# The last batch's stacked queries and keys in the ring of tiles, its fourth layer due sooner

### Which function is being tuned?

```python
x = _layernorm(x + _L0_gnn_ref(x, adj, adj[None], ...))   # 8 heads, leaky-relu scores, prior
x = _layernorm(x + _L1_gnn_ref(x, adj, ...))              # 1 head, leaky-relu scores
x = _layernorm(x + _L2_gnn_ref(x, adj, ...))              # softmax inside chunks of 128 neighbours
x = _layernorm(x + _L3_gnn_ref(x, adj, ...))

def _L3_gnn_ref(x, adj, wq, bq, wk, bk, wv, bv, wo, bo):   # the fourth layer, H = 4, HD = 32
    q, k, v = ...                                          # x @ w.T + b, split into heads
    scores = jnp.einsum('bhnd,bhmd->bhnm', q, k) / jnp.sqrt(jnp.float32(HD))
    scores = jnp.where(adj[None, None] == 0, -jnp.inf, scores)
    attn = jnp.nan_to_num(jax.nn.softmax(scores, axis=-1), nan=0.0)
    out = jnp.einsum('bhnm,bhmd->bhnd', attn, v)
    return out.transpose(0, 2, 1, 3).reshape(b, n, D_OUT) @ wo.T + bo
```

### What does the change do?

The last batch's stacked queries and keys of the fourth layer are laid into the ring (tiles 0 to 3, seen as float16) instead of `qs[3]` and `ks[3]`. Their stacking, and the read of the rows of maxima, then wait for the last matmuls that read the ring instead of the seventh batch's last scores. The two rows of ones under the keys are copied over from `ks[3]` by one more DMA. In the plan, the last batch's maxima and fourth layer are due 100 us earlier.

```diff
--- before.py
+++ after.py
@@ -45,6 +45,7 @@
 L1_STEP = 2.86
 TWO_STEP = 6.11
 THREE_STEP = 7.84
+LAST_AHEAD = 100.0
 SIGNAL = 0.05
 BANKS = 8
 ONE_BANK = ("sc", "tbc", "mt", "den", "av")
@@ -74,12 +75,13 @@
 
 
 
-    def __init__(self, b):
+    def __init__(self, b, last):
+        ahead = LAST_AHEAD if last else 0.0
         self.tiles = b * SLOT
         self.one = b * SLOT + ONE_AT
         self.two = b * SLOT + TWO_AT
-        self.maxima = b * SLOT + MAXIMA_AT
-        self.three = b * SLOT + THREE_AT
+        self.maxima = b * SLOT + MAXIMA_AT - ahead
+        self.three = b * SLOT + THREE_AT - ahead
 
     def tile(self, g, jt, q):
         return self.tiles + 2.0 + TILE_STEP * (32 * g + 4 * jt + q)
@@ -101,7 +103,8 @@
 
 
     def __init__(self, B):
-        self.at = [Times(b) for b in range(B)]
+        self.at = [Times(b, b == B - 1) for b in range(B)]
+        self.in_ring = (3, B - 1)
         units, tiles, rows, u0, lds, xts, u3, edges, absents = [], [], [], [], {0: [], 1: [], 2: []}, [], [], [], []
         for b, at in enumerate(self.at):
             units += [(at.unit(layer, i), (layer, b, i)) for layer in (2, 3) for i in range(2 * NT)]
@@ -213,6 +216,11 @@
             step(t + 5.0, ("gam", b), ("rs", b, s), *inputs)
         else:
             step(t + 5.0, ("norm", b, s), ("rs", b, s))
+
+    def operands_free(layer, b):
+        if (layer, b) == seq.in_ring:
+            return [("gmm", b, 1, NT - 1), ("l1mm", b, 7)]
+        return [("sc", layer, b - 1, 2 * NT - 1, h) for h in range(4) if b]
 
     def project(t, layer, b):
         x = ("xtc", layer, b)
@@ -239,7 +247,7 @@
                  when(not older, "eds", NT - 1))
             step(t1 + 2.0, ("lo", layer, b, i), ("hi", layer, b, i))
             step(t1 + 3.0, ("stack", layer, b, i), ("lo", layer, b, i),
-                 *(("sc", layer, b - 1, 2 * NT - 1, h) for h in range(4) if b))
+                 *operands_free(layer, b))
         use(t + 12.0, ("v", layer, b), ("vb", layer, b), x)
         step(t + 13.0, ("vb", layer, b), ("v", layer, b), when(b, "av", layer, b - 1, 2 * NT - 1))
 
@@ -365,7 +373,7 @@
         use(t0 + 91.0, ("mt", b), ("mrl", b), ("mto", b))
         step(t0 + 91.5, ("mrw", b), ("mt", b), when(b, "mrd", b - 1))
         step(t0 + 91.7, ("mrl", b), ("mrw", b))
-        step(t0 + 92.0, ("mrd", b), ("mrl", b), *(("sc", 3, b - 1, 2 * NT - 1, h) for h in range(4) if b))
+        step(t0 + 92.0, ("mrd", b), ("mrl", b), *operands_free(3, b))
         for i in range(2 * NT):
             main_unit(at.unit(3, i), 3, b, i)
         step(at.load(3), ("ld", b, 3), ("st", b, 4), *seq.x_freed_by(("ld", b, 3)))
@@ -685,6 +693,15 @@
         s_ed = sem("edge_made")
         s_set = sem("weights_ready")
         s_fin = sem("all_stored")
+
+        def operand(m, l, b):
+
+            if (l, b) == seq.in_ring:
+                return ring[:, 2 * m:2 * m + 2, :].rearrange("p a n -> p (a n)").bitcast(F16).rearrange("p (h n) -> p h n", h=4)
+            return (qs, ks)[m][l]
+
+        def stacked(l, b):
+            return s_stack[l], 96 * (b + 1) + (16 if (l, b) == seq.in_ring else 0)
 
         def slot(stage):
             if width(stage) == 1:
@@ -856,7 +873,9 @@
                         sp.wait_ge(*filled(("sc", l, b - 1, 0, 0)))
                     sp.dma_start(parts_d[l - 2, m, :, :, :, :].rearrange("c h d n -> (h d) c n"), hilo[:, m, :, :])\
                         .then_inc(s_part[m], 16)
-                    if b:
+                    if (l, b) == seq.in_ring:
+                        sp.wait_ge(s_gmm, len(sums_use))
+                    elif b:
                         for h in range(4):
                             sp.wait_ge(*filled(("sc", l, b - 1, 2 * NT - 1, h)))
                     else:
@@ -864,18 +883,21 @@
                         for t in FIRST_IN[l, m]:
                             sp.wait_ge(s_adjT[t], 32)
                     sp.wait_ge(s_part[m], 16 * parts[l, b])
-                    dst = (qs, ks)[m][l]
+                    dst = operand(m, l, b)
+                    if m and (l, b) == seq.in_ring:
+                        sp.wait_ge(s_ones, 7)
+                        sp.dma_start(dst[ROWS:ROWS + 2, :, :], ks[l][ROWS:ROWS + 2, :, :]).then_inc(s_stack[l], 16)
                     for r, part in enumerate(((0, 0, 1), (0, 1, 0))[m]):
                         sp.dma_start(dst[r * HD:(r + 1) * HD, :, :],
                                      parts_d[l - 2, m, part, :, :, :].rearrange("h d n -> d h n")).then_inc(s_stack[l], 16)
                 elif name == "mrd":
                     b, = key
                     sp.wait_ge(*freed(("mt", b)))
-                    if b:
+                    if b and (3, b) != seq.in_ring:
                         for h in range(4):
                             sp.wait_ge(*filled(("sc", 3, b - 1, 2 * NT - 1, h)))
                     for k in range(2):
-                        sp.dma_start(qs[3][ROWS + k:ROWS + k + 1, :, :].rearrange("p h (t i) -> p (h t) i", i=P), mrow[:, k, :])\
+                        sp.dma_start(operand(0, 3, b)[ROWS + k:ROWS + k + 1, :, :].rearrange("p h (t i) -> p (h t) i", i=P), mrow[:, k, :])\
                             .then_inc(s_mr, 16)
             sp.wait_ge(s_st[1], 16 * sts[1])
 
@@ -1501,10 +1523,10 @@
                 elif name == "mx":
                     b, it, h = key
                     if it == 0:
-                        pe.wait_ge(s_stack[3], 96 * (b + 1))
+                        pe.wait_ge(*stacked(3, b))
                     for c in range(2):
-                        ins = mm(o[:, c * HALF:(c + 1) * HALF], qs[3][0:ROWS, h, it * P:(it + 1) * P],
-                                 ks[3][0:ROWS, h, c * HALF:(c + 1) * HALF], start=True, stop=True)
+                        ins = mm(o[:, c * HALF:(c + 1) * HALF], operand(0, 3, b)[0:ROWS, h, it * P:(it + 1) * P],
+                                 operand(1, 3, b)[0:ROWS, h, c * HALF:(c + 1) * HALF], start=True, stop=True)
                     ins.then_inc(s_xw, 1)
                 elif name == "mt":
                     b, = key
@@ -1516,10 +1538,10 @@
                     cols = slice(half * HALF, (half + 1) * HALF)
                     n_rows = ROWS + (2 if l == 3 else 0)
                     if i == 0:
-                        pe.wait_ge(s_stack[l], 96 * (b + 1))
+                        pe.wait_ge(*stacked(l, b))
                         if l == 3:
                             pe.wait_ge(s_mr, 32 * (b + 1))
-                    mm(o, ks[l][0:n_rows, h, jt * P:(jt + 1) * P], qs[l][0:n_rows, h, cols], start=True, stop=False)
+                    mm(o, operand(1, l, b)[0:n_rows, h, jt * P:(jt + 1) * P], operand(0, l, b)[0:n_rows, h, cols], start=True, stop=False)
                     mm(o, identb[:, :], absent[:, jt, cols], start=False, stop=True).then_inc(s_xw, 1)
                 elif name == "den":
                     b, i = key
```

### Where does the old version spend its time?

One profiled execution on the slowest core, in us unless ns is written; L12 is line 12 of the kernel. 1 busy time (PEld: TensorE's weight loads), 2 busy tenths in 40 slices (PEclk: granted clock), 3 DMA queues, 4 the chain that ended last, 5 costly groups with the idle time before them and its releaser, 6 DMA issues.

```text
span 2039.6 us, 30547 instructions
## 1 busy us (share of the span) xinstructions
PE 1731.8 (85%) x10360; PEld 671.2 (33%) x10360; DVE 1619.6 (79%) x2819; ACT 1172.0 (57%) x2115; POOL 547.1 (27%) x405
## 2 busy tenths in 40 slices
PE   4566779868989989898989989998989898988877
PEld 1124225323423334332423333332433343322312
DVE  7998798898999789878989799878987776265361
ACT  5011234426665766457655766457655776698585
POOL 0000354412340244104330245004330333154000
PEclk9777879978999999999999999999999999999959
DMA  9242531443244413551154413452152303210210
GB/s 309 86 140 83 176 120 57 145 144 100 68 140 131 137 55 100 154 166 58 68 155 143 128 37 108 145 156 63 53 155 94 99 16 94 73 47 17 74 40 11
DMA packets 142649, 211.43 MB, mean 104 GB/s; under 512 B 9824, under 2 KB 86112, under 8 KB 142496
## 3 DMA queue, kind: packets, MB, share of 16 engines
q1 hardware_dynamic: 141344, 205.29, 33.2%
q10 hardware_dynamic: 1152, 4.19, 0.5%
HBM read 169.22 MB, written 40.11 MB: 103 GB/s over the span
## 4 chain that ended last, share of the span: by engine, by line
PE 48%; DVE 24%; issue 9%; ACT 8%; DMA 7%; POOL 2%; SPq 1%; DVEq 0%; ACTq 0%; POOLq 0%
DVE ring L1160 10%; PE psX L1522 8%; PE psX L1548 8%; PE psX L1429 8%; PE psX L1523 7%; ACT psX L1041 5%; PE psX L1530 3%; PE psX L1484 3%; DVE psX L1350 3%; DMA parts_d<-hilo 3%; ACT pair L1065 2%; DMA ks<-parts_d 2%; PE psX L1506 2%; DMA edges<-edge_d 2%; PE psX L1492 2%
## 5 line engine op out<-in xcount | busy, mean ns | idle before, releaser
L1065 ACT ACTIVATE pair<-psX 128x512 f32<-128x512 f32 x1024 | 547.3, 600 | 288.6 <-PE psX L1523 288.0
L1160 DVE SCALAR_TENSOR_TENSOR ring<-rho,cj,edges 128x1024 f32<-128x1024 f32 x448 | 602.2, 1389 | 48.2 <-DMA edges<-edge_d 21.8
L903 POOL TENSOR_SCALAR pair<-pair 128x1024 f32<-128x1024 f32 x256 | 320.0, 1254 | 692.8 <-ACT pair L1065 692.5
L1522 PE MATMUL psX<-qs,ks 96*128 96x512 f16 (+1 forms) x1024 | 397.8, 388 | 60.9 <-DVE chunk L1378 16.1
L1523 PE MATMUL psX<-absent,identb 128*128 128x512 fp8e4 x1024 | 394.7, 385 | 0.0
L1429 PE MATMUL psX<-ring,vp 128*32 128x512 f32 x2048 | 290.8, 691 | 80.4 <-DVE ring L1160 72.4
L1350 DVE CUSTOM_DVE_ANT_0 psX<-psX,absrow 128x1024 f32<-128x1024 f32 x256 | 309.4, 1236 | 43.4 <-PE psX L1506 43.3
L1041 ACT ACTIVATE psX<-psX,mcol 128x1024 f32<-128x1024 f32 x256 | 279.1, 1090 | 97.4 <-DVE mcol L1350 96.6
L1548 PE MATMUL psX<-pair,vals 128*32 128x512 f32 x2048 | 275.5, 609 | 4.2 <-ACT den_log L1076 2.0
L1522 PEld LDWEIGHTS psX<-qs,ks 96*128 96x128 f16 (+1 forms) x1024 | 100.5, 98 | 431.0 <-issue 203.3
L913 POOL TENSOR_TENSOR U<-U,chunk 128x512 f32<-128x512 f32 x112 | 163.9, 1463 | 224.0 <-DVE chunk L1378 223.2
(11 more groups left out here) (143 smaller groups left out, 1525.7 us busy)
## 6 DMA issues: line engine op xcount, KB each, us to landing
edges<-edge_d SPq DMA_DIRECT2D x112, 512.0 KB, 3.4
rho<-rows_d SPq DMA_DIRECT2D x64, 512.0 KB, 4.8
absrow<-absent_d SPq DMA_DIRECT2D x64, 256.0 KB, 2.6
xb<-xs_d SPq DMA_DIRECT2D x32, 512.0 KB, 4.1
parts_d<-hilo SPq DMA_DIRECT2D x32, 512.0 KB, 5.0
xs_d<-xb SPq DMA_DIRECT2D x24, 512.0 KB, 3.2
qs<-parts_d SPq DMA_DIRECT2D x48, 256.0 KB, 3.9
ks<-parts_d SPq DMA_DIRECT2D x48, 256.0 KB, 4.0
```

The lines of the kernel that those rows point to most:

```text
L903: nc.gpsimd.tensor_scalar(tile, tile, math.exp(CLIP), math.exp(-CLIP), ALU.min, ALU.max).then_inc(s_clip, 1)
L1065: nc.scalar.activation(pair[:, 2 * (m % 2) + h // 2, (h % 2) * HALF:(h % 2 + 1) * HALF], slot(use), ACT.Exp)\
L1160: nc.vector.scalar_tensor_tensor(g_buf(stage), rho_buf(("rho", b, h)), cj[:, b % 2, jt, h:h + 1], edge, ALU.max, ALU.mult).then_inc(s_mul, 1)
L1522: mm(o, ks[l][0:n_rows, h, jt * P:(jt + 1) * P], qs[l][0:n_rows, h, cols], start=True, stop=False)
```

### How fast was the old version?

| | |
|---|---|
| time, median of 3 | 2040.36 us (2033.56 to 2041.47) |
| profiled execution, its own time | 2041.39 us |
| its span | 2039.6 us |
| TensorE (PE) busy | 1731.8 us, 85% |
| VectorE (DVE) busy | 1619.6 us, 79% |
| ScalarE (ACT) busy | 1172.0 us, 57% |
| GpSimd (POOL) busy | 547.1 us, 27% |
| granted TensorE clock, mean | 0.937 |

### What was expected?

Near the end a wait, then ScalarE, bounds the kernel. First maximum near 1917 us, ScalarE's 45 us chain to about 1965 us, fourth layer 12 us earlier, the rest unchanged: 2028 us, 8 times in 10 between 2018 and 2040 us.

### Faster or slower?

New time over old: 0.9938, so faster.

| | before | after |
|---|---|---|
| median time | 2035.58 us (7 runs) | 2026.01 us (7 runs) |
| ratio | 1 | 0.9938, 95% interval 0.9923 to 0.9953 |
| profiled span | 2039.6 us | 2027.8 us |
| granted TensorE clock, mean | 0.937 | 0.935 |

The kernel is faster by 0.62%; of the 2040.36 us from which the forecast started that is 12.6 us. The quotient of the two medians is 0.9953, at the edge of the interval, and that of the two means 0.9940; the text goes by the ratio in the table. The page's sums hardly move: TensorE is busy for 1724.0 us (1731.8 before) and ScalarE for 1170.4 us (1172.0). It is a matter of order near the end.

What follows compares the result with a forecast made beforehand.

Steps and rivals of the forecast that it cites:

- The first maximum starts 17 us earlier.: Last batch's fourth-layer stacking: with the old wait gone, the second store comes near 1905 us and the first maximum near 1917 us.
- The fixed order holds maxima ahead of the seventh batch's last units, so some work waits: 8.5 us of ScalarE, a chain of 45 us.: From about 1910 us: some 11 us of seventh-batch work moves among the maxima; ScalarE's 36.7 us chain becomes 45 us.
- Of the 5.5 us from the last maximum to the fourth layer a part is hidden under leftover units.: After the last maximum: leftover units partly cover 5.5 us, so the fourth layer starts near 1966 us instead of 1978 us.
- What follows it stays.: From the last batch's fourth-layer start to the kernel's end: time unchanged.
- The way to the other side: TensorE idles long, its clock falls and the stretch is bound by TensorE.: Among the maxima: clock falls to 0.50, time about 2046 us; chance of slower by over 0.5% was 0.08.

### Why was the prediction right?

The prediction was 2028 us from 2040.36 us, a ratio of 0.9939; 0.9938 was measured. The direction and the size were right, and the chief mechanism too, but one lock was not seen, and three terms of the sum were off in ways that partly cancel. That the fourth decimal agrees is luck: counted from the first store, the two traces account for 10.1 us.

The main cause of the measured outcome: the last batch's maxima no longer stand behind the seventh batch's last scores and what followed them. Two locks lay one behind the other, ending within 1 us: the stacking into a tile still in use, and the seventh batch's output normalisation on VectorE, which fitted into that wait. The ring takes the first away, the earlier due times move the second behind the maxima. With the wait for the seventh batch's last scores put back and everything else of the change kept, the ratio was 1.0007. With the operands in the ring and the due times of before it was 0.9977: the first maximum came 13.5 us sooner, and 7.7 us went back, mostly to 6.7 us of VectorE work (5.5 us of it the normalisation) that had been hidden in the wait and now stood among the maxima. With the ring, the due times of before and only the normalisation ordered behind the maxima it was 0.9908.

- "The first maximum starts 17 us earlier." Right in kind: counted from the first store it came on ScalarE 18.9 us earlier (18.4 instead of 37.3 us). The first store landed in 2.78 us, not in about 5, and the second took 4.97 us instead of 5.63 us.
- "The fixed order holds maxima ahead of the seventh batch's last units, so some work waits: 8.5 us of ScalarE, a chain of 45 us." Right in its cause and its length, by another sum. Fourteen exponentials ran after the first maximum, but only nine of them before the last: about 4.6 us at the 0.51 us each that seven in a row take (an estimate). Another 2.3 us were idle time of ScalarE, behind TensorE at the low clock. The maxima took 44.1 us from the first start to the last, instead of 36.6 us. TensorE stood still for 3.6 us ahead of them because the plan let the stacking land too early. With the stacking planned 4 us later the stretch was 39.2 us and the ratio 0.9901.
- "Of the 5.5 us from the last maximum to the fourth layer a part is hidden under leftover units." Wrong: the sum left about 1 us of it (1965 to 1966 us), and it grew to 9.0 us. The leftover exponentials delayed the rows of maxima, and then a weighted sum (1.07 us), the last batch's values (1.98 us) and the seventh batch's output matmul (1.79 us) stood on TensorE ahead of the first score; before, they had run inside the wait. What was hidden in a wait has to go somewhere when the wait goes.
- "What follows it stays." Off by 2.2 us in the kernel's favour: from the first score to the end it took 59.1 us instead of 61.3 us, since the clock was already back (the last section).
- The sum by rows is 18.9 gained, 7.5 and 3.5 given back, 2.2 gained: 10.1 us from the store on, in one pair of executions, where 12.4 us had been forecast in all; the timed interval is 9.6 to 15.7 us. The fourth layer began 7.9 us earlier after the store, not 12 us.
- "The way to the other side: TensorE idles long, its clock falls and the stretch is bound by TensorE." Half of it happened: TensorE idled 3.6 us and the granted clock fell to 0.50. The stretch as a whole was not bound by it: from 1920 to 1940 us TensorE was busy for 16.86 us, VectorE for 20.00 us, ScalarE for 19.56 us. Its end was: when the leftover scores came between the last maxima, the chain of waits lay on TensorE from 1946.2 to 1953.1 us, up to 1952.6 us at the low clock, and VectorE waited for its matmuls.
- Not seen at all: what the earlier due times were for. The prediction counted them as a cost, as maxima issued too early, and would have forecast more for the ring alone (the fourth layer near 1963.6 us, by what was expected of that kernel before it ran). The rows were there: in the kernel before, VectorE's normalisation ended at 1932.9 us, and the last stacking read landed at 1933.7 us.

The Trainium skill (Perfetto Trace Analysis, Optimization Strategy) says that a kernel whose most-contended engine changes over time can gain by interleaving its regimes. This case agrees for the normalisation: among the maxima, where VectorE is full, it took 5.5 us; in the changed kernel it runs under the fourth layer, from 1968.7 to 1975.3 us, and TensorE, which carries the chain there, was busy for all of that time. It does not agree for the units of the fourth layer run among the maxima: both need ScalarE, and with seven of their exponentials taken out the maxima were 4.9 us shorter.

### What carries over to other kernels?

Before a wait is taken away, list what runs inside it and when the last of that ends: here the chain of waits named a DMA that landed at 1933.7 us, and a vector engine's work for another batch ended 0.8 us before it. So the first maximum came only 2.1 us sooner (ratio 0.9994) when both stores of the operands were issued early and the order stayed; the freed buffer with its plan otherwise as before gave 0.9977, and with that work ordered behind the maxima as well 0.9908. In a kernel with an order fixed at build time, a freed buffer and a new order are one change; here the new due times without the freed buffer changed no order at all, and the buffer without them gave little. And work that is put among a stretch bound by the engine it needs lengthens it: the 5.5 us of normalisation on VectorE cost 5.5 us among the maxima (44.3 against 38.8 us), and at most 1.2 us in the neighbouring stretch, which TensorE carries (60.3 against 59.1 us).

### What did the runs show of the hardware beyond what was expected?

In the changed kernel TensorE's granted clock fell from 1.00 (2.4 GHz) to 0.50 (1.2 GHz) at 1911.6 us, while TensorE stood idle (1909.7 to 1913.3 us), and stayed there while it ran maxima with gaps; it came back at 1952.6 us, while scores of the seventh batch ran among the last maxima. In the kernel before nothing but maxima and their tail preceded the fourth layer, and its first scores ran at the low clock. The chain of waits of before:

```profile
1981.46 0.43 PE psX L1523
...
1982.61 0.22 PE psX L1522
```

and of the kernel after, from its first score:

```profile
1968.88 0.22 PE psX L1545
1969.09 0.22 PE psX L1544
```

The matmuls of a score and of its mask pace at 0.43 us each at the low clock and at 0.22 us at the full one. The first ten of the fourth layer took 4.3 us in the kernel before (1978.32 to 1982.61 us) and 2.2 us in the changed one (1968.66 to 1970.84 us), and from its first score to the end the changed kernel took 2.2 us less. The maxima alone did not suffer from the low clock: from 1920 to 1946 us of the changed kernel TensorE was busy for 22.0 of 26 us and VectorE for all 26. It did cost time once scores and a weighted sum came among them: the eight matmuls of that sum took 1.87 us at 1949.8 us, where 1.00 us is usual at the full clock, and VectorE stood idle for 1.7 and 2.9 us behind TensorE.

The first store of the last batch's queries came up to 12.8 us apart (1891.4 to 1904.2 us) in seven profiled executions whose TensorE order is the same up to there. What moves it was not looked into; it is as large as the change, so that one profile against another would have misjudged it, and both the stretches counted from a common event and the repeated timings were needed.
